# Neighbourhood attention: the first head's scores move ahead of the reciprocal, the projection behind the third head's transposes

**Profiler page.** How to read it: one execution, slowest core, us unless ns; L and a number is a source line. 1 busy time by engine, 2 the same in 40 slices (tenths; PEclk the granted TensorE clock), 3 DMA queues, 4 the chain that set the end, 5 groups by cost and what they waited for, 6 DMA issues and landing times. The chain is left out here.

```text
span 2819.3 us, 93457 instructions
## 1 busy us (share of the span) xinstructions
PE 2444.5 (87%) x37584; PEld 1494.6 (53%) x37584; DVE 1796.7 (64%) x5508; ACT 1662.5 (59%) x3262; POOL 400.9 (14%) x394
## 2 busy tenths in 40 slices
PE   4889898998559999999927969999999999999955
PEld 3666666666423333333312247777777777777721
DVE  3666666666468888888612447677677677677622
ACT  3777777777456666666611346666666666666610
POOL 4122221220001212222220001001001001001000
PEclk8999999999879999999965979999999999999966
DMA  5323222222201111111155833333333333333379
GB/s 107 97 79 87 76 81 72 67 71 67 76 15 38 53 60 60 60 38 60 45 121 167 239 94 94 99 94 94 98 95 94 97 96 94 98 95 94 86 214 305
DMA packets 349358, 266.41 MB, mean 94 GB/s; under 512 B 102897, under 2 KB 312434, under 8 KB 347314
## 3 DMA queue, kind: packets, MB, share of 16 engines
q1 hardware_dynamic: 337362, 235.46, 29.9%
q0 software_dynamic: 2880, 16.78, 2.3%
q10 hardware_dynamic: 8704, 8.39, 1.0%
HBM read 147.50 MB, written 113.11 MB: 92 GB/s over the span
## 5 line engine op out<-in xcount | busy, mean ns | idle before, releaser
L1516 DVE COPY wf<-ps_w 128x512 f32<-128x512 f32 x1024 | 659.4, 686 | 278.8 <-PE ps_w L1410 278.8
L1480 ACT COPY wf<-ps_w 128x512 f32<-128x512 f32 x1024 | 579.1, 591 | 383.5 <-PE ps_w L1407 382.7
L1427 PE MATMUL ps_y<-wf,u_w 128*32 128x128 f32 x16384 | 554.0, 276 | 0.1
L697 PE MATMUL ps_f<-h_sb,w2t 128*128 128x512 f32 x1024 | 513.0, 621 | 20.0 <-ACT h_sb L763 20.0
L1427 PEld LDWEIGHTS ps_y<-wf,u_w 128*32 128x32 f32 x16384 | 417.6, 110 | 54.1 <-issue 1.2
L1407 PE MATMUL ps_w<-v_w,mst 54*128 54x128 bf16 x4096 | 357.7, 219 | 37.7 <-DVE wf L1516 26.7
L763 ACT ACTIVATE h_sb<-ps_h 128x512 f32<-128x512 f32 x512 | 278.7, 594 | 157.4 <-PE ps_h L690 157.3
L1410 PE MATMUL ps_w<-v_w,mst 51*128 51x128 bf16 x4096 | 360.8, 220 | 0.0
L1407 PEld LDWEIGHTS ps_w<-v_w,mst 54*128 54x128 bf16 x4096 | 233.2, 94 | 201.0 <-issue 107.7
L407 ACT ACTIVATE a_prob<-a_neg,a_nmax 128x308 f32<-128x308 f32 x512 | 285.4, 558 | 63.3 <-DVE a_nmax L460 63.1
L401 ACT COPY a_prob_t<-a_ps_t 128x384 f32<-128x384 f32 x512 | 241.4, 472 | 95.5 <-PE a_ps_t L325 95.5
(11 more groups left out here) (206 smaller groups left out, 3007.4 us busy)
## 6 DMA issues: line engine op xcount, KB each, us to landing
prod_d<-y_sb SPq DMA_DIRECT2D x128, 256.0 KB, 2.2
sig_d<-spec SPq DMA_DIRECT2D x16, 1024.0 KB, 9.7
a_sig<-sig_d SPq DMA_DIRECT2D x64, 256.0 KB, 3.2
y_t<-prod_d SPq DMA_DIRECT2D x256, 64.0 KB, 2.4
inv_d<-g_sb SPq DMA_DIRECT2D x128, 128.0 KB, 2.4
g_in<-inv_d SPq DMA_DIRECT2D x16, 1024.0 KB, 8.6
a_v_win<-v_d SPq DMA_DIRECT2D x256, 55.0 KB
a_x_tok<-in_x POOLq DMA_DIRECT2D x32, 256.0 KB, 3.8
```

The source lines that it names most:

```text
L697: pe.matmul(ps_o[h][:, :], w2t[:, c, :], h_sb[u % 4][:, :], start=(c == 0), stop=(c == CHUNKS - 1)).then_inc(h_used, 1)
L1427: mm = pe.matmul(ps_y[q][32 * j:32 * j + 32, (s % 4) * 128:(s % 4 + 1) * 128], by, wf[u % 2][:, col:col + 2, :], start=(c == 0), stop=(c = ...
L1480: nc.scalar.copy(wf[u % 2][:, 0:128, EG * g:EG * g + EG], ps_w[2 * (n % 2)][:, :].rearrange("p (e c) -> p c e", e=EG)).then_inc(p_copied, 1)
L1516: dve.tensor_copy(wf[u % 2][:, 128:256, EG * g:EG * g + EG], ps_w[2 * (n % 2) + 1][:, :].rearrange("p (e c) -> p c e", e=EG)).then_inc(q_c ...
```

**Starting point.**

| what | value |
|---|---|
| time, median of 3 runs | 2822.65 us (2813.72 to 2825.22) |
| profiled execution | 2821.08 us, span 2819.3 us |
| reciprocals of `mix`, first to last start | 73.1 to 745.7 us |
| TensorE busy from 500 to 600 us | 90.74 us, granted clock 1.00 |
| VectorE, ScalarE busy from 500 to 600 us | 66.98 us, 76.13 us |
| granted TensorE clock, mean over the span | 0.936 |

**Reference program.**

```python
x = x + _L0_conv_ref(_gn(x), w_qkv, b_qkv, rpb, w_proj, b_proj)   # this phase
...
scores = jnp.einsum('bxyhd,bxiyjhd->bxyhij', q, kn)
scores = scores + jnp.transpose(bias, (1, 2, 0, 3, 4))
attn = jax.nn.softmax(scores.reshape(B, H, W, nh, k * k), axis=-1)
out = jnp.einsum('bxyhij,bxiyjhd->bxyhd', attn, vn)
out = out.reshape(B, H, W, C) @ w_proj + b_proj
```

**Modification.** VectorE did `mix` of tile T-3 before the four shifts of tile T and `total` after the second; now `mix` comes after the first shift and `total` after the third. TensorE projected tile T-3 between the second and the third head's transposes; now it does so after the third head's. No instruction is added or removed.

```diff
--- before.py
+++ after.py
@@ -360,10 +360,10 @@
                 if 0 <= T - 1 < TILES:
                     turn(T - 1, 0)
                     turn(T - 1, 1)
+                if 0 <= T - 1 < TILES:
+                    turn(T - 1, 2)
                 if 0 <= T - 3:
                     project(T - 3)
-                if 0 <= T - 1 < TILES:
-                    turn(T - 1, 2)
                 if T < TILES:
                     for _ in items(T):
                         item(n)
@@ -489,12 +489,12 @@
             for T in range(TILES + 3):
                 if T in (0, ACROSS, NT - ACROSS):
                     dve.wait_ge(biased[(0, ACROSS, NT - ACROSS).index(T)], 16 * TR)
-                if T >= 3:
-                    mix(T - 3)
                 for h in range(HEADS):
                     if T < TILES:
                         shift(T, h)
-                    if h == 1 and T >= 3:
+                    if h == 0 and T >= 3:
+                        mix(T - 3)
+                    if h == 2 and T >= 3:
                         total(T - 3)
                 if T < TILES:
                     for _ in items(T):
```

**Outcome.** Change in run time: +1.2%.

The changed kernel took 2853.44 us (median; 2849.69 to 2857.99) against 2821.11 us of the kernel before in the same comparison: ratio 1.0118, interval 1.009 to 1.0146. It is slower by about 32 us.

A forecast was written before the change was run, and what follows sets the result against it. TensorE's program order was taken to set the pace: 0.6 us more a tile, 0.35 us after q or k items, less 0.11 us of waits, given as about 0.44 us over 125 tiles, 55 us: 2877 us, range 2845 to 2898.

The forecast's parts named there:

- the projection starts 0.9 us later behind a turn whose item leaves VectorE free: Attention loop: VectorE first waits for and does a score pass, so the projection moves from 424.83 to about 425.75, 0.9 us.
- the third transposes, moved ahead, fill 0.33 us of that: TensorE, ahead of the projection: the moved third transposes fill about 0.33 us, so the loop grows by some 0.6 us.
- the growth of 0.44 us a turn: Attention loop: net growth of about 0.44 us a tile, over 125 tiles 55 us.
- 0.6 us in some 71 turns: Attention loop: growth of some 0.6 us a tile, after the third transposes fill part of the projection's delay.
- 0.35 us in 54 k and v turns: Tiles after a q or k item: VectorE's item already held the reciprocal late, so growth of only 0.35 us.
- 0.11 us in all: TensorE's transposes: their 12.9 us of waits, 0.11 us a tile, mostly vanish as ScalarE gets its first exponent earlier.
- The strongest way to the other side: Attention loop: 34.6 us and part of 12.9 us of waits gained, about 2782 us; faster by over 0.5% had 0.05.

**Why the prediction came out as it did: the right cause, a term too large.**

The prediction was 2877 us, slower by 55 us, in a range of 2845 to 2898; measured were 2853.44 us, slower by 32 us. Sign and mechanism held, the growth per turn was mis-sized. (A turn is called by the item that it carries: x, the transposition of a chunk of the input, or q, k or v, a projection of it.)

**Main cause.** The change put the 0.95 us reciprocal behind the first shift, and so behind the wait for scores that TensorE only begins at the top of the same turn. In the kernel before the reciprocal started 0.1 to 0.5 us into a turn, in the changed one at 1.03 us, and the projection, which waits for it, moved from 1.72 us to 2.44 us (means from 100 to 700 us). With the reciprocal alone moved back ahead of the first shift, all else as changed, the kernel took 2793.48 us instead of 2853.44 us. VectorE's part of the change alone made it 2878.0 us against 2817.95 us; TensorE's part alone left it at 2817.94 us.

**The step "the projection starts 0.9 us later behind a turn whose item leaves VectorE free"** was right: forecast was 2.46 us into the turn, measured 2.41 to 2.45 us in the usual turns of every kind. Two of its parts were off and cancelled, which was luck: the first shift starts 0.61 to 0.64 us into the turn and not at 0.57 us, and it holds the reciprocal up for 0.39 to 0.40 us and not for 0.49 us. The Trainium skill, "PSUM — Partial Sum Buffer", section "Engine vs sequencer instructions", says that VectorE's queue is strictly first in, first out and that matmuls start and complete in program order. The trace agrees: in a v turn that began at 414.45 us the reciprocal, whose input had been ready, started only at 415.49 us, behind the shift that waited until 415.10 us. With VectorE's part alone, where the projection stood ahead of the third transposes, these did not pass it while it idled TensorE for 1.03 us.

**The step "the third transposes, moved ahead, fill 0.33 us of that"** held in the turns with an item, in an indirect way. They now wait 0.33 us for ScalarE's copy, but that wait lies inside the wait for the projection's operand. With VectorE's part alone the loss was 60 us, with both parts 32 us: TensorE's new order gives back 28 us of what VectorE's costs. It gives nothing in turns without an item (4.97 us either way), and nothing where VectorE isn't late (ratio 0.9994 with TensorE's part alone).

**The failed term is the growth of 0.44 us a turn.** Measured was 0.24 us (672.6 us to 702.9 us over 127 turns). It was too large in four places.

First, it does not follow from its own parts: 0.6 us in some 71 turns and 0.35 us in 54 k and v turns, less 0.11 us in all, are 0.38 us a turn or 48 us, not 55 us.

Second, the wait in front of the fourth transposes was averaged from the list of waits, 12.9 us over 113 turns, 0.11 us each. But it stood in 30 turns only, nearly all of them x turns (0.20 us) or turns without an item (0.63 us). In x turns the item's start to the fourth transposes took 0.80 us before and 0.43 us after, so 0.37 us came back there, because ScalarE got its first exponent sooner. In turns without an item the 0.63 us went altogether. They still grew, because the weighing now waits 0.29 us for `total`, as the forecast had said that it may; with `total` put back they took 4.83 us in place of 4.97 us. So x turns grew by 0.15 us and turns without an item by 0.07 us: 14 and 23 turns together by 4 us, where 0.6 us less 0.11 us each would be 18 us.

Third, behind an x turn the forecast took VectorE as free; it was held by its own item statistics, the projection came at 1.73 us rather than 1.54 us, and q turns grew by 0.35 us and not 0.6 us.

Fourth, k and v turns were given 0.35 us; from 1.86 us to 2.45 us less 0.33 us is 0.26 us, which is what they grew by. 125 turns at 0.24 us are 30 us, and the measured time follows.

**The strongest way to the other side**, that ScalarE's earlier start and the filled gap win 40 us, named a real effect that this order can't collect, because the projection is what comes last. With the reciprocal in front and the first shift still ahead of the multiplication, the kernel took 2793.48 us, 24 us below the kernel before. Its fourth transposes started 2.73 us into an x turn in place of 2.99 us.

**What misled in the waits.** The list of waits points at the wrong part of the change: TensorE's wait for ScalarE's copy rose from 12.9 to 34.9 us, two thirds of the loss, and its wait for VectorE fell from 34.6 to 19.4 us. But with TensorE's part alone that same wait rose to 46.6 us and the time stayed. And where VectorE's part stood alone, 100.9 us of waits of the projection were put down to ScalarE's copy, for which it does not wait.

**What to carry to other kernels.**

Before a dependent operation is put behind another on an in-order engine, compare when the inputs of both arrive in the loop: here the reciprocal's input was there at the top of each turn, the first head's scores 0.6 us later. Here the long operation (0.95 us) belonged into that gap, and only the short multiplication (0.29 us) behind the first shift. Work out a change of order for each kind of turn, from its starts, and not from summed waits; the waits named may trade places while the turn stays as long as it was. The Trainium skill, "Perfetto Trace Analysis", section "Optimization Strategies", advises to work on the engine that blocks the matmul engine where that one idles; here this was VectorE, busy for only 63% of the changed kernel's span, and its order alone moved the kernel from 2853.44 us to 2793.48 us.

**What was not expected of the hardware.**

A projection that waited for its operand kept TensorE for 0.32 to 0.33 us until the next matmul (422.40 to 422.73 us in an x turn of the changed kernel). With the reciprocal alone moved back ahead, the same two instructions did not wait and took 0.22 us (409.72 to 409.94 us), their weight loads (from 409.61 us) lying beside the transposes before them. So a projection that waited cost 0.1 us more than its wait. It is what the traces show side by side, turn after turn; no run changed it by itself.
